# The last half-chunk of streamed second weights cut into two quarters in an 8-core attention and expert-merged feed-forward layer

**Profiler page.** How to read it: one execution, slowest core, us unless ns; L and a number is a source line. 1 busy time by engine, 2 the same in 40 slices (tenths; PEclk the granted TensorE clock), 3 DMA queues, 4 the chain that set the end, 5 groups by cost and what they waited for, 6 DMA issues and landing times.

```text
span 1230.9 us, 15115 instructions; the slowest of 8 cores (1212.1 to 1230.9 us)
## 1 busy us (share of the span) xinstructions
PE 911.0 (74%) x5300; PEld 506.6 (41%) x5362; DVE 798.8 (65%) x680; ACT 366.2 (30%) x945; POOL 19.5 (2%) x34
## 2 busy tenths in 40 slices
PE   1977898888888884999999975574746475757566
PEld 1433447777767763444444432231313132323222
DVE  4436308999889989566666634666666575657573
ACT  2535554666666665443334410000000000000000
POOL 1000000000000000000000000000000000000000
PEclk9988999999999997999999996787878787888878
DMA  9994406998989999999999999999999999999993
GB/s 242 231 223 156 137 1 216 306 309 273 301 294 297 305 301 304 315 331 332 331 328 326 338 330 309 314 332 347 315 332 316 340 313 334 326 323 343 322 327 158
DMA packets 53065, 356.32 MB, mean 289 GB/s; under 512 B 5920, under 2 KB 6080, under 8 KB 13440
## 3 DMA queue, kind: packets, MB, share of 16 engines
q1 hardware_dynamic: 43920, 319.84, 78.3%
q0 software_dynamic: 4144, 18.88, 7.2%
q10 hardware_dynamic: 4928, 16.65, 4.0%
HBM read 353.25 MB, written 12.58 MB: 297 GB/s over the span
## 4 chain that ended last, share of the span: by engine, by line
DMA 57%; DVE 21%; PE 10%; issue 7%; ACT 4%; DVEq 0%; SPq 0%; ACTq 0%
DMA ring_s<-ws 51%; DVE acc_s L451 12%; PE bank L259 6%; DMA ring_s<-x 4%; DVE Z_s L546 4%; DVE Z_s L451 2%; ACT Z_s L680 2%; PE bank L280 2%; DMA acc_s<-xh 1%; PE bank L414 1%; DVE lnst_s L462 1%; DVE nmax_s L525 1%; PE bank L236 0%; DVE Z_s L475 0%; ACT Z_s L641 0%
## 5 line engine op out<-in xcount | busy, mean ns | idle before, releaser
L451 DVE SCALAR_TENSOR_TENSOR acc_s<-ring_s,gbc_s,acc_s 128x2048 f32<-128x2048 f32 x192 | 451.2, 2350 | 169.5 <-DMA ring_s<-ws 166.6
L414 PE MATMUL bank<-Z_s 128*128 128x512 bf16 x1003 | 248.0, 409 | 186.7 <-DVE Z_s L451 184.2
L414 PEld LDWEIGHTS bank<-Z_s 128*128 128x128 bf16 x1024 | 105.3, 104 | 329.4 <-issue 227.8
L398 PE MATMUL bank<-xnT_s,Z_s 128*128 128x512 bf16 x1003 | 222.3, 382 | 1.3 <-issue 0.3
L398 PEld LDWEIGHTS bank<-xnT_s,Z_s 128*128 128x128 bf16 x1024 | 100.8, 98 | 122.6 <-issue 3.5
L451 DVE SCALAR_TENSOR_TENSOR acc_s<-ring_s,gbc_s 128x2048 f32<-128x2048 f32 x32 | 75.2, 2351 | 100.9 <-DMA ring_s<-ws 100.6
L742 ACT ACTIVATE Z_s<-bank,cf_s 128x512 bf16<-128x512 f32 x128 | 88.0, 687 | 131.6 <-PE bank L398 131.6
L280 PE MATMUL bank<-xnT_s,Z_s 128*128 128x208 bf16 (+3 forms) x1280 | 125.2, 259 | 1.4 <-ACT Z_s L659 1.1
L280 PEld LDWEIGHTS bank<-xnT_s,Z_s 128*128 128x128 bf16 x1280 | 118.7, 100 | 3.1 <-issue 2.1
L451 DVE SCALAR_TENSOR_TENSOR Z_s<-ring_s,gbc_s,acc_s 128x2048 bf16<-128x2048 f32 x32 | 75.1, 2348 | 10.0 <-DMA ring_s<-ws 7.2
L680 ACT ACTIVATE Z_s<-bank,nmax_s 104x120 bf16<-104x120 f32 (+1 forms) x160 | 55.0, 369 | 81.0 <-DVE nmax_s L525 81.0
(11 more groups left out here) (61 smaller groups left out, 534.5 us busy)
## 6 DMA issues: line engine op xcount, KB each, us to landing
ring_s<-ws SPq DMA_DIRECT2D x288, 1024.0 KB, 10.1
ring_s<-x SPq DMA_DIRECT2D x16, 1024.0 KB, 13.3
xnT_s<-yd POOLq DMA_DIRECT2D x1, 4096.0 KB, 24.2
yd<-Z_s POOLq DMA_DIRECT2D x9, 416.0 KB, 6.4
cb_s<-xoT ACTq DMA_DIRECT2D x7, 512.0 KB, 15.3
Z_s<-xoT ACTq DMA_DIRECT2D x7, 512.0 KB, 10.5
out<-cb_s ACTq DMA_DIRECT2D x7, 512.0 KB, 9.5
out<-Z_s ACTq DMA_DIRECT2D x7, 512.0 KB, 9.3
```

Source lines behind the costliest of these rows:

```text
L398: mm = tensor.matmul(bank[(n + 4) % 8], m1v[g % SLOTS][:, kt, ft * 128:(ft + 1) * 128], xnT3[:, kt, WIN + tb * 512:WIN + (tb + 1) * 512], ...
L414: mm = tensor.matmul(ps, m2v[k % 2][:, ft, :], u[:, 16 * half + ft, tb * 512:(tb + 1) * 512], start=(half == 0 and ft == 0), stop=(half == ...
L451: vector.scalar_tensor_tensor(dst, slot(k), gbc[:, e:e + 1], slot(k - 1) if e == 0 else acc, op0=ALU.mult, op1=ALU.add).then_inc(v_mg, 1)
```

**Timings so far.**

| | before |
|---|---|
| median of 3 runs | 1231.74 us (1229.37 to 1243.35) |
| the profiled execution's own time | 1232.53 us |
| its span, slowest core (core 0) | 1230.9 us |
| spans of the eight cores | 1212.1 to 1230.9 us |
| busy TensorE matmul / VectorE / ScalarE | 911.0 / 798.8 / 366.2 us |
| memory traffic | 356.32 MB, mean 289 GB/s |
| the chain that ended last: DMA / VectorE / TensorE | 57% / 21% / 10% of the span |

**Reference program.**

```
xn  = layernorm(x)                                   # x: (4, 4096, 1024)
y   = window_attention(xn; wq, wk, wv) @ wo          # 8 heads, window of 16
h   = relu(xn @ gate_w1.T + gate_b1)
g   = mean over tokens of (h @ gate_w2.T + gate_b2)  # (batch, 8)
mW1 = W1 + sum_e g[e] * TW1[e]                       # (4096, 1024), per batch row
mW2 = W2 + sum_e g[e] * TW2[e]                       # (1024, 4096)
u   = gelu(xn @ mW1.T + b1 + g @ Tb1)
out = x + y + u @ mW2.T + b2 + g @ Tb2
```

**Change tried.** The second weights' last block (nine items of 1 MB) is stored as 18 items of 512 KB: nine for feature tiles 0 to 7, then nine for tiles 8 to 15. They go through the same four ring slots, of which each now fills half. VectorE merges each quarter by eight multiply-adds of 1,024 elements per partition instead of 2,048, so there are 264 merges instead of 256; the four evacuations of the chunk before, which stood between the merges of the last block, stand between those of the first quarter. TensorE multiplies the first quarter into all four banks, waits for merge 264, and multiplies the second quarter bank by bank, telling VectorE after each bank. The residual of the last chunk is issued behind the 18 items after the fifth merge of the second quarter.

```diff
-    din("ws", (288, 128, 2048))
+    din("ws", (279, 128, 2048))
+    din("wl", (18, 128, 1024))
...
-    NITEM = 16 + 288
+    NITEM = 16 + 279 + 18
+
+    def merged(j):
+        if j < 279:
+            return 8 * (j // 9) + max(j % 9, 1)
+        return 248 + 8 * ((j - 279) // 9) + max((j - 279) % 9, 1)
...
-                sync.wait_ge(v_mg, 8 * (j // 9) + max(j % 9, 1))
-            sync.dma_start(out=slot(k), in_=ap["ws"][k - 16]).then_inc(d_ring[k % 4], 16)
-        sync.wait_ge(v_mg, 8 * 31 + 5)
+                sync.wait_ge(v_mg, merged(j))
+            if k < 16 + 279:
+                sync.dma_start(out=slot(k), in_=ap["ws"][k - 16]).then_inc(d_ring[k % 4], 16)
+            else:
+                sync.dma_start(out=slot(k)[:, 0:1024], in_=ap["wl"][k - 16 - 279]
+                               ).then_inc(d_ring[k % 4], 16)
+        sync.wait_ge(v_mg, merged(NITEM - 4 - 16))
         sync.dma_start(out=slot(NITEM), in_=ap["xoT"][7]).then_inc(d_ring[NITEM % 4], 16)
...
-                    for ft in range(16):
+                    for ft in range(8 if k == 15 else 16):
                         mm = tensor.matmul(ps, m2v[k % 2][:, ft, :],
...
-                    if half == 1:
+                    if half == 1 and k < 15:
                         mm.then_inc(t_o, 1)
...
+        tensor.wait_ge(v_mg, 264)
+        for tb in range(4):
+            for ft in range(8, 16):
+                mm = tensor.matmul(bank[4 + tb], m2v[1][:, ft, :],
+                                   u[:, 16 + ft, tb * 512:(tb + 1) * 512], start=False, stop=(ft == 15))
+            mm.then_inc(t_o, 1)
...
-            g, e = m // 8, m % 8
-            k = 16 + 9 * g + 1 + e
+            g, e = min(m // 8, 31), m % 8
+            k = 16 + 9 * (m // 8) + 1 + e
+            w = slice(0, 1024) if g == 31 else slice(0, 2048)
...
+            if g == 31:
+                dst = acc[:, w] if e < 7 else m2[1][:, 1024 * (m // 8 - 31):1024 * (m // 8 - 30)]
             vector.scalar_tensor_tensor(
-                dst, slot(k), gbc[:, e:e + 1], slot(k - 1) if e == 0 else acc,
+                dst, slot(k)[:, w], gbc[:, e:e + 1], slot(k - 1)[:, w] if e == 0 else acc[:, w],
                 op0=ALU.mult, op1=ALU.add).then_inc(v_mg, 1)
...
-        for m in range(PER_IT * (NCH + 1), 256):
+        for m in range(PER_IT * (NCH + 1), 264):
             merge(m)
             k, e = m // 8 - 16, m % 8
-            if k >= 3 and k % 2 == 1 and e in (2, 6):
+            if 3 <= k <= 15 and k % 2 == 1 and e in (2, 6):
```

More of the change, by code:

```diff
@@ L824 @@
                   .reshape(8, 128, 1024)),
-        "ws": ct(np.concatenate([s1, s2], axis=0)),
+        "ws": ct(np.concatenate([s1, s2[0:135]], axis=0)),
+        "wl": ct(s2[135:144].reshape(9, 128, 2, 1024).transpose(2, 0, 1, 3).reshape(18, 128, 1024)),
         "cf": ct(np.concatenate([parts[n] for n in CF], axis=1).astype(np.float32)),
```

**Estimate beforehand.** The end was taken as a chain of ring transfers, merges, last matmuls, evacuation and store. Second-quarter matmuls ending near 1217.5 instead of 1227 save 9.5 us at best; less 1.5 us for the ring, 1223.7 us, range 1218 to 1230.

**Effect.** Faster: a run takes 0.53% less time than it did.

| | before | after |
|---|---|---|
| median (18 runs each) | 1232.99 us | 1226.73 us |
| ratio, 95% interval | | 0.9947 (0.993 to 0.9965) |
| profiled execution, its time | 1232.53 us | 1226.56 us |
| spans of the eight cores | 1212.1 to 1230.9 us | 1211.5 to 1224.9 us |

Executions in a slower state, in which the cores of a die run at a lower clock (0.78 instead of 0.90 in the one after), are left out of the ratios: 1258.92 us before, 1249.61 us after, and among the changed kernels of the experiments 1253.88 us with rows of 4 KB and 1251.66 us with eight half slots and the wait for both quarters.

What follows compares the result with a forecast made beforehand.

Steps and rivals of the forecast that it cites:

- The mechanism: End of the kernel: TensorE multiplies the first quarter in formerly idle time, leaving 32 matmuls behind the last merge; 9.5 us at best.
- the term for the ring: Last block's stream: 1.5 us off the gain, as four slots hold half the bytes and each item pays merge, signal, issue.
- 8.0 us forecast for the last stretch: From the block before to the end: 9.5 us saved at best, with 1.5 us taken off for the ring.
- The early matmuls: Behind the projection: first quarter merged near 1196, its 32 matmuls run from 1203.6 to 1210.5 at 0.216 us each.
- When the second quarter is ready: Last merge: ready near 1208.5 to 1211, its 32 matmuls ending near 1217.5 instead of 1227.
- The clock: TensorE in the last half-chunk: early matmuls fill the idle time, so the clock doesn't fall; no loss for a late quarter.
- The residual: Ring's last slot: the 1 MB item must be there before an evacuation that comes 4 us earlier; no separate cost given.
- The strongest way to slower: Ring: half-size items land in 9.5 to 10.5 us, 18 take 53 instead of 29 us, end near 1247; slower over 1%: 0.06.

**Why the prediction was right.**

The kernel became 0.53% faster, 1226.73 us where 1223.7 was forecast. The mechanism was as forecast; the term for the ring was too small, and a loss of clock that comes with a late second quarter was left out. That the time came out so near is in part luck: of the 8.0 us forecast for the last stretch 4.2 came, and some 2 us more came from ahead of it, of which the forecast said nothing.

**What happened, outright.** Cutting the last block of streamed weights lets TensorE multiply the first half of it while the second half is still being streamed and merged, in a stretch in which it had been idle. In means of the eight cores, 16.3 us lay between the last merge and the start of the last evacuation before, and 8.4 us after. With TensorE made to wait for both quarters and all else as in the changed kernel, it was 16.3 us again and the ratio 1.0005: without the matmuls drawn ahead no gain was left. Against it, the last merge itself came 34.3 us after the end of the merge of the block before instead of 30.5, because four slots, each half filled, keep too few bytes on their way. With the same 512 KB items in eight half slots, the last merge came at 31.0 us. The ratio was 0.9904 instead of 0.9947, but the two were not run side by side, and beside the eight half slots a kernel with four half-filled ones (the store moved behind the last merge) took only 0.8 us more in its one execution. So that the eight half slots bring the stream in sooner is shown, and by how much they shorten the whole is not.

**The early matmuls (right).** The forecast put the first quarter's 32 matmuls behind the projection, ready long before and at full clock. On core 4 the quarter was merged at 1194.5, the projection ended at 1200.2, and the 32 matmuls took 7.07 us. At best, the stretch behind the last merge shrinks by 9.0 us (16.3 to 7.3), and 7.3 us was reached on four cores. Of the 9.0 us, 32 matmuls at 0.216 us are 6.9; ten matmuls that before ran at half the clock (0.427 us each on core 0) would make the other 2.1.

**When the second quarter is ready (too early).** The forecast put it at 1208.5 to 1211 on core 0, that is 28 to 30 us behind the block before, and took 1.5 us off its gain for the ring. It came at 33.2 to 36.8 us. This is the mis-sized term: the ring cost 3.8 us on the last merge, of which the eight half slots gave back 3.3. Even they did not bring it ahead of the 30.5 us of before, as the forecast had hoped from a half-size last merge with no evacuations in front of it. The arithmetic that would have told it stands in the measured turn of the ring, the time in which each slot is filled, merged and issued again: 18 items in 34.3 us by fours make 7.6 us a turn, about the 6.4 us of landing (core 4's median) and the 1.28 us of a merge. Four slots of 1 MB took 30.5 / 9 x 4 = 13.6 us for twice the bytes. With half the bytes in the ring a turn would have had to fall to 6.8 us (half of 13.6) to hold the old rate, and it didn't.

Neither the row length nor the store did it: the kernel before with rows of 4 KB had its last merge at 31.6 us, and the changed kernel with the store moved behind the last merge at 33.9. Nor did the size of a transfer: 512 KB items in eight half slots kept the DMA share at 0.95 to 1.01. The Trainium skill, in "DMA: Bandwidth & Descriptors", section "Bandwidth", advises batching transfers to 1 MiB or more for at least 75% of peak; its measurements are of one core, while here all eight stream. Here, over the eight cores, the stretch moved 323 to 352 GB/s with 1 MB items before, 310 to 346 GB/s with 512 KB items in eight half slots, and 276 to 308 GB/s with the same items in four half-filled slots, so the smaller size lost far less than the emptier ring.

**The clock (left out).** A late second quarter costs more than the wait on some cores. Two cores of the changed kernel show both cases: core 6 had 3.4 us without a matmul, the granted clock stayed 1.00, and 32 matmuls took 7.07 us; core 4 had 4.4 us, and the clock fell to half (0.50 of full, 1.2 GHz) for the next 4.5 us. The matmuls of the second quarter on core 6, then the windows of core 6 and of core 4 from the end of the first quarter's matmuls on, columns as above:

```profile
1213.13 7.07 PE L444 MATMUL bank<-Z_s 128*128 128x512 bf16 x32 [3.37 <-DVE Z_s L471]
```

```profile
1209.80:1213.10 3.30, 0.00 (x0) 0.00 (x0) 2.77 (x3) 0.00 (x0) 0.00 (x0) 1.00 0.82 287
1213.10:1220.20 7.10, 7.07 (x32) 3.04 (x32) 2.25 (x3) 0.00 (x0) 0.00 (x0) 1.00 0.33 119
```

```profile
1207.10:1211.50 4.40, 0.03 (x1) 0.00 (x0) 3.91 (x4) 0.00 (x0) 0.00 (x0) 0.75 0.85 296
1211.50:1216.00 4.50, 4.46 (x11) 1.61 (x12) 0.75 (x1) 0.00 (x0) 0.00 (x0) 0.50 0.14 60
1216.00:1221.00 5.00, 4.81 (x21) 1.96 (x20) 1.54 (x3) 0.00 (x0) 0.00 (x0) 0.99 0.29 110
```

On four of the eight cores the stretch behind the last merge was 9.0 to 9.6 us instead of 7.3, which makes 1.0 us in the mean. The Trainium skill, in "TensorE: Matmul & The Clock Gate", Part 1, says that the half rate is the default and that activity releases it; the rows of core 4 agree (0.50 behind the idle time, 0.99 after 4.5 us of matmuls).

The length of the wait alone doesn't tell whether the clock falls. In the changed kernel with the store moved behind the last merge, core 7 kept the full clock over 3.16 us without a matmul (32 matmuls in 7.07 us), while core 1 lost it over 3.08 us:

```profile
1206.58 8.42 PE L444 MATMUL bank<-Z_s 128*128 128x512 bf16 x32 [3.08 <-DVE Z_s L471]
```

```profile
1206.60:1209.50 2.90, 2.90 (x8) 1.03 (x9) 1.15 (x2) 0.00 (x0) 0.00 (x0) 0.53 0.31 124
```

**The residual (right).** The last chunk's residual was forecast to be needed sooner. On core 6 the first evacuation waited 2.86 us for it, but the four caught up, and the last one waited for its matmuls alone:

```profile
1215.84 0.75 DVE L601 SCALAR_TENSOR_TENSOR ring_s<-bank,cf_s,ring_s 128x512 f32<-128x512 f32 x1 [2.86 <-DMA ring_s<-xoT]
...
1220.31 0.75 DVE L601 SCALAR_TENSOR_TENSOR ring_s<-bank,cf_s,ring_s 128x512 f32<-128x512 f32 x1 [0.97 <-PE bank L444]
```

**The strongest way to slower (didn't come).** It took a landing time of 9.5 to 10.5 us for 512 KB, from transfers on another queue, and 53 us for 18 items. With four on their way they landed in 5.6 to 6.4 us (medians of the eight cores), and the 18 took 34.3 us. With eight on their way the same transfers took 10.3 to 11.6 us: their landing time depended on what was queued with them, so the figure of another queue didn't carry over.

**Open.** The time fell by more than the last stretch did, and so it is in every kernel whose last block is streamed in quarters. Against the kernel before (times by the ratio where there is one, stretches against its first trace):

| kernel | time, us | last stretch, us |
|---|---|---|
| the changed kernel | -6.5 | -4.2 |
| with eight half slots | -11.9 | -8.3 |
| with TensorE waiting for both quarters | +0.6 | +4.4 |
| with both of these edits | -2.7 (interval -7.7 to +2.3) | +0.6 |
| with the store behind the last merge (one execution) | -10.3 | -4.2 |
| the kernel before with rows of 4 KB (one execution) | +1.9 | +1.0 |

The 2 to 6 us in between lie ahead of the last block. They don't come from taking the slowest core: the mean span of the eight cores, as a median over the executions, was 11.1 us less with eight half slots and 1.0 us more with TensorE waiting. As all five kernels in quarters agree in sign, chance alone is unlikely; but where the time is won isn't found, because the point from which the stretch is counted differs between single executions by as much (the block before begins its last merge at a mean of 1166.7 to 1178.1 us in the eight traces).

**To carry to other kernels.**

Cutting the last streamed block lets the consumer start on half of it, and is worth what the consumer needs for that half, less what the finer stream costs. When items in a ring are made smaller, make the slots more in the same measure: count the bytes on their way, not the items. Halving the items with the slots kept at four halved the merge here (2.35 to 1.28 us), but brought the landing only from 10.1 to 6.4 us (medians of the slowest cores), so a turn of the ring took more than half as long as before for half the bytes.

**What was not expected of the hardware.**

Twice as many 512 KB transfers on their way landed in 11.2 us each instead of 6.4 (medians of the slowest cores), and the 18 of them were merged 3.3 us sooner: here the short landing time was a sign of a starved queue. And an idle time of 3.4 us left TensorE's clock at full while one of 4.4 us, on another core of the same run, halved it for the 4.5 us behind it, so that a wait 1.0 us longer cost about 2 us more in the matmuls (9.32 against 7.07). Near 3 us it went either way: 3.16 us without a matmul kept the clock on one core and 3.08 us lost it on another of the same run.
